# Attention's rotation, values, scaling and waits rearranged in a two-feed-forward block on one core

## The chip, the core and the metric

The kernel runs on one core of one Trainium2 chip. The metric is device time in microseconds (us). Three runs of the kernel before took 536.96, 537.87 and 534.38 us; the median is 536.96. The engines are named as the profile names them: PE is TensorE, PEld its weight loads, DVE VectorE, ACT the scalar engine, POOL GpSimd, SP the engine that issues most DMAs.

## The reference

A block of three parts, each on a layer-normalised input and added to the running x of 8 x 256 tokens by 128 channels, all in float32: half a mixture-of-experts feed-forward, an attention, and the same half feed-forward again. Only the attention is touched by the change. Scaling factors of 8 on Wq and Wk make its scores large.

```python
q = (x @ Wq).reshape(B, T, H, D).transpose(0, 2, 1, 3)      # 16 heads of 64
k = (x @ Wk).reshape(B, T, Hkv, D).transpose(0, 2, 1, 3)    # 4 key heads, each for 4 q heads
v = (x @ Wv).reshape(B, T, Hkv, D).transpose(0, 2, 1, 3)
q = _apply_rope(q, cos, sin); k = _apply_rope(k, cos, sin)
att = jnp.einsum('bhtd,bhsd->bhts', q, k) / math.sqrt(D)
att = jax.nn.softmax(jnp.where(mask, att, -jnp.inf), axis=-1)    # causal, T = 256
y = jnp.einsum('bhts,bhsd->bhtd', att, v)
return y.transpose(0, 2, 1, 3).reshape(B, T, H * D) @ Wo

x = x + 0.5 * _L0_ffn_ref(_layernorm(x, axis=-1), ...)
x = x + _L0_attn_ref(_layernorm(x, axis=-1), ...)
x = x + 0.5 * _L0_ffn_ref(_layernorm(x, axis=-1), ...)
```

## The kernel before

Each engine has its own instruction queue, written out by hand, and takes it in order; semaphores, whose names tell what is done, tie the queues. The attention takes its eight batches in turn, each in eight steps; a step p handles a pair of heads that lie in one 128-row tile, and the eight pairs p of a batch make its 16 heads. Batches 1 to 6 run in a loop that holds two of them; batch 0 (`first`) and batch 7 (`last`) are written out around it, with a prologue ahead and a tail behind.

TensorE's step p is a pipeline over pairs (lines by the profile's numbers). `qk` (L652, L655) writes the scores of pair p: q and keys lie channel-major, 64 rows a head, in qT and kT. The first head's scores always go to bank 0, the second's to bank 1 or 3 in turn. `p_transposes` (L664) turns the probabilities of the pair before, one head at a time, into bank 4 or 5; causally a head has three blocks of 128. `q_proj` (L637) projects four heads of q in every odd step, into bank 2. `inverse_rows` (L673) transposes the widened inverses of the row sums of pair p - 2 into the right half of bank 6, and `pv` (L686) multiplies that pair's probabilities with the values into the left half. `kv_proj` (L622) in steps 1 and 2 projects keys and values of 128 tokens of the next batch with tokens on the partitions, and `k_transposes` (L629) in steps 4 and 6 turns the rotated keys channel-major; both go through bank 2 too. `o_proj` (L698) adds pair p - 3 to the output in bank 7.

Bank 2 is shared: `use` counts its uses in order, `s_proj` is raised by each write and `s_pcopy` by each copy out of it, and a writer waits for `s_pcopy` of all uses ahead of its own.

VectorE subtracts the causal mask and takes the row maxima (`row_max`, L1239 and L1242), inverts row sums (L1223), copies keys and values out of bank 2 (L1212, L1217), multiplies raw q by cosines (L1197), adds the sines' part (L1204) and scales y by the inverse rows (`scale_y`, L1232). That last instruction also carries the wait for the next step's scores and for the exponentials that free the score buffers. The scalar engine takes the exponentials (L862, L864), copies transposed probabilities (L871), inverse rows (L877) and raw q (L853). GpSimd multiplies the swapped q by sines (L373), rotates keys in five instructions for each 128 tokens (L360 to L367), and widens the inverses of a pair to 256 columns (L382). SP issues four DMAs for each group of q, which swap the halves of its heads.

## Time and profile before

| | before |
|---|---|
| median of three runs | 536.96 us (534.38 to 537.87) |
| the profiled execution's own time | 534.21 us |
| its span, first to last instruction | 532.3 us |
| busy: PE, DVE, ACT, POOL | 444.7, 332.2, 316.1, 199.0 us |
| mean granted clock of TensorE | 0.907 of full speed |

The page's part on slices shows the three parts of the block: the first feed-forward up to about 118 us, attention from there to some 427 us, and the second feed-forward. In the table by slices the digits of PE are 9 all through the attention's middle.
### The profile page before, as it was taken

The page shows a single profiled execution, that of the slowest core. Times are in us where ns is not written, and L with a number is a line of the kernel's source. Part 1 is how long each engine was busy: PE and PEld are TensorE (multiplying, and loading weights), DVE is VectorE, ACT ScalarE, POOL GpSimd, SP SyncE. Part 2 cuts the span into 40 slices and gives each one's busy share as a digit, 9 for nine tenths or more (in the row PEclk, how much of TensorE's full clock was granted, in tenths as well). Part 3 has the DMA queues.
Part 4 walks back from the last instruction along what each step waited for, and adds up shares of the span by engine and source line. Part 5 has one row for each costly group of instructions (what it writes and reads, how often), then busy time and mean ns, then how long its engine had stood idle before and what let it go on. Part 6 is the DMA issues. An engine that isn't in the chain of part 4 may idle for free.

```text
span 532.3 us, 11203 instructions
## 1 busy us (share of the span) xinstructions
PE 444.7 (84%) x3248; PEld 309.9 (58%) x3248; DVE 332.2 (62%) x1424; ACT 316.1 (59%) x999; POOL 199.0 (37%) x250
## 2 busy tenths in 40 slices
PE   0935799985699999999999999999999565579996
PEld 0734667652356666666676766666675445367763
DVE  4778576654666565565665656556566387676663
ACT  1547433321278778787787877877888462833331
POOL 2004774003064372643644536336232000677300
PEclk9965699995589999999999999999999895579998
DMA  8951322000111111111101010110100021122102
GB/s 266 411 154 40 82 75 53 1 1 1 25 36 41 31 31 31 30 39 26 35 24 40 20 41 20 39 40 20 40 22 20 2 80 40 48 79 75 39 1 80
DMA packets 24066, 29.04 MB, mean 55 GB/s; under 512 B 7888, under 2 KB 18256, under 8 KB 23760
## 3 DMA queue, kind: packets, MB, share of 16 engines
q1 hardware_dynamic: 20800, 21.41, 14.1%
q0 software_dynamic: 3072, 6.30, 4.5%
q10 hardware_dynamic: 144, 0.76, 0.4%
q8 instruction: 20, 0.33, 0.3%
q14 instruction: 30, 0.25, 0.2%
HBM read 15.87 MB, written 4.19 MB: 38 GB/s over the span
## 4 chain that ended last, share of the span: by engine, by line
PE 67%; DVE 12%; ACT 6%; issue 6%; POOL 5%; DMA 3%; DVEq 0%; ACTq 0%; SPq 0%; POOLq 0%
PE bank L573 12%; PE bank L686 9%; PE bank L664 8%; PE bank L655 5%; PE bank L637 5%; PE bank L652 5%; PE bank L698 5%; POOL bufB L348 5%; PE bank L622 4%; PE bank L673 4%; DVE bufB L1232 3%; PE bank L560 2%; PE bank L536 2%; PE bank L472 2%; DVE xn L966 2%
## 5 line engine op out<-in xcount | busy, mean ns | idle before, releaser
L348 POOL DMA_INDIRECT bufB<-gather_table,token_u x64 | 65.1, 1017 | 95.4 <-DVE token_u L1052 76.8
L871 ACT COPY bufB<-bank 128x384 f32<-128x384 f32 x128 | 61.4, 479 | 46.4 <-PE bank L664 36.3
L1232 DVE TENSOR_TENSOR bufB<-bank,bufB 128x256 f32<-128x256 f32 x64 | 27.2, 424 | 91.7 <-PE bank L655 81.8
L382 POOL TENSOR_TENSOR inv_wide<-rinv,const 128x256 f32<-128x256 f32 x64 | 48.9, 765 | 79.0 <-DVE rinv L1223 77.9
L664 PE MATMUL bank<-const,bufC 128*128 128x128 f32 x384 | 68.7, 288 | 0.0
L373 POOL TENSOR_TENSOR bufA<-bufA,const 128x512 f32<-128x512 f32 x32 | 43.4, 1358 | 59.2 <-DMA bufA<-bufA 59.2
L573 PE MATMUL bank<-bufA,bufB 128*128 128x512 bf16 (+1 forms) x384 | 64.7, 326 | 0.0
L864 ACT ACTIVATE bufC<-bufB,nmax 128x256 f32<-128x256 f32 x128 | 63.9, 499 | 0.0
L664 PEld LDWEIGHTS bank<-const,bufC 128*128 128x128 f32 x384 | 41.8, 141 | 34.8 <-issue 28.2
L862 ACT ACTIVATE bufC<-bufB,nmax 128x128 f32<-128x128 f32 x128 | 52.1, 407 | 11.7 <-DVE nmax L1242 11.2
L1242 DVE CUSTOM_DVE_ANT_0 bufB<-bank,const 128x256 f32<-128x256 f32 x128 | 53.6, 419 | 0.0
L573 PEld LDWEIGHTS bank<-bufA,bufB 128*128 128x128 bf16 x384 | 37.6, 98 | 24.7
L655 PE MATMUL bank<-bufC,bufA 64*128 64x256 f32 x256 | 39.4, 385 | 0.0
L698 PE MATMUL bank<-wo,bufB 128*128 128x128 f32 x256 | 39.2, 276 | 0.0
L1239 DVE CUSTOM_DVE_ANT_0 bufB<-bank,const 128x128 f32<-128x128 f32 x128 | 35.3, 276 | 4.5 <-PE bank L655 4.3
L637 PE MATMUL bank<-xnT,wq 128*128 (+1 forms) x128 | 35.8, 405 | 1.3 <-DVE hT L1212 0.8
L430 PE MATMUL bank<-const,xn 128*128 128x128 f32 x48 | 11.7, 394 | 27.3 <-DVE xn L966 27.3
L698 PEld LDWEIGHTS bank<-wo,bufB 128*128 128x128 f32 x256 | 33.6, 192 | 0.3 <-issue 0.3
L673 PE MATMUL bank<-const,inv_wide 128*128 128x128 f32 x128 | 25.8, 284 | 9.5 <-DVE bufB L1232 9.5
L652 PE MATMUL bank<-bufC,bufA 64*128 64x128 f32 x256 | 32.1, 328 | 0.7 <-DVE nmax L1242 0.7
L1106 DVE TENSOR_TENSOR hidden<-hg,bank 64x256 f32<-64x256 f32 x32 | 13.4, 418 | 29.4 <-ACT hg L824 29.1
L686 PE MATMUL bank<-bufB,bufC 128*64 128x256 f32 (+1 forms) x256 | 28.6, 345 | 0.0
(138 smaller groups left out, 906.7 us busy)
## 6 DMA issues: line engine op xcount, KB each, us to landing
bufA<-bufA SPq DMA_DIRECT2D x128, 64.0 KB, 2.0
w_gu<-gate_up_dram SPq DMA_DIRECT2D x1, 4096.0 KB, 12.7
w_down<-down_dram SPq DMA_DIRECT2D x1, 2048.0 KB, 17.6
gather_table<-xn SPq DMA_DIRECT2D x2, 1024.0 KB, 10.9
x<-x_dram SPq DMA_DIRECT2D x4, 256.0 KB, 6.4
gather_table<-wdense SPq DMA_DIRECT2D x2, 512.0 KB, 4.2
bufB<-gather_table,token_u POOLq DMA_INDIRECT x64, 2.7
const<-shape_constants_dram ACTq DMA_DIRECT2D x1, 741.5 KB, 5.1
```

The source lines that it names most:

```text
L348: nc.gpsimd.indirect_dma_start(out=rows[:, j, :], out_offset=None, in_=table, in_offset=bass.IndirectOffsetOnAxis(ap=token_u[:, j:j + 1], ...
L573: last = mm(bank[NEAR_BANK[b]][:, 0:cols.stop - cols.start], yw[:, 4 * c + q, part, :], near_onehot[:, c % 2, q, cols], start=(c == 0 and ...
L637: last = mm(bank[2][:, k * T:(k + 1) * T], wq[:, 4 * g + 2 * k:4 * g + 2 * k + 2, :].rearrange("p h d -> p (h d)"), xs, start=True, stop=True)
L652: mm(banks[k][:, 0:P], qT[halves[k], p, 0:P], kT[halves[k], slot, p // 4, 0:P], start=True, stop=True)
L655: last = mm(banks[k][:, P:3 * P], qT[halves[k], p, P:T], kT[halves[k], slot, p // 4, :], start=True, stop=True)
L664: last = nc.tensor.transpose(bank[4 + h % 2][:, t * P:(t + 1) * P], pr[:, h % 4, t * P:(t + 1) * P], ident)
L686: last = mm(o[:, 0:T] if kt == 0 else o[:, P:T], kvn[slot][:, kt, G * D + g * D:G * D + (g + 1) * D], pt[:, 0:T] if kt == 0 else pt[:, T:3 ...
L698: last = mm(bank[7][:, j * C:(j + 1) * C], yT[:, q, j * P:(j + 1) * P], wo[:, q, :], start=(q == 0 and j == 0), stop=(q == PAIR - 1 and j ...
L862: nc.scalar.activation(pr[:, r, 0:P], sm[:, k, 0:P], ACT.Exp, bias=nmax[:, k, 0:1], scale=-1.0, accum_out=sums[:, 0:1])
L864: nc.scalar.activation(pr[:, r, P:3 * P], sm[:, k, P:3 * P], ACT.Exp, bias=nmax[:, k, 1:2], scale=-1.0, accum_out=sums[:, 1:2]).then_inc(s ...
L871: nc.scalar.copy(pT[:, h % 4, :], bank[4 + h % 2][:, 0:3 * P]).then_inc(s_pt, 1)
L1242: vec.tensor_tensor_reduce(out=sm[:, k, P:3 * P], in0=s[:, P:3 * P], in1=causal, scale=-0.125, scalar=3e38, op0=ALU.add, op1=ALU.min, accu ...
```

## The change

Four things are done otherwise in the attention, and the feed-forwards are left as they are.

Values and scaling go by four heads, two pairs: `pv` writes pair 2q into the left half and pair 2q + 1 into the right half of bank 6, in odd steps, and `scale_y` scales 512 columns at once. Inverse rows of two pairs, four transposes, go through bank 2 as a use of their own ("r0" to "r3") and are copied out by the scalar engine, 512 columns at once. In odd steps they come first in TensorE's queue; `qk` comes behind the first probability transposes; the projection comes last.

Keys are projected channel-major like a group of q, 256 tokens at once, and rotated by the same path; the key transposes and the token-major rotation are gone. Values are a projection of their own.

The rotation: VectorE copies the raw projection out of bank 2 (`s_raw` lets the swap go) and multiplies it from bank 2 by cosines straight into qT or kT (`s_pcopy` frees the bank). GpSimd multiplies the swapped halves by sines and adds them. GpSimd also copies x for the value projection.

The wait for the next scores and exponentials is carried by a one-element fill (`scores_ready`) at the end of VectorE's step.

```diff
-        yT = attn(PAIR * T).rearrange("p (j t) -> p j t", t=T)
-        pT = attn(4 * 3 * P).rearrange("p (k t) -> p k t", t=3 * P)
+        yT = attn(4 * T).rearrange("p (j t) -> p j t", t=T)
+        pT = attn(8 * 3 * P).rearrange("p (k t) -> p k t", t=3 * P)
         sm = attn(2 * 3 * P).rearrange("p (k t) -> p k t", t=3 * P)
-        kd = attn(TPB * G * D).rearrange("p (j n) -> p j n", j=TPB)
-        inv_rows = attn(2 * T).rearrange("p (k t) -> p k t", t=T)
+        inv_rows = attn(2 * 2 * T).rearrange("p (k t) -> p k t", t=2 * T)
...
+        QUAD = PAIR // 2
+        PROLOGUE = ("k", "v", "q0", "q1")
+        BODY = ("q2", "r3", "k", "q3", "r0", "v", "q0", "r1", "q1", "r2")
+        BODY_LAST = ("q2", "r3", "q3", "r0", "r1", "r2", "r3")
...
+        PROJ_STEP = {0: "q2", 1: "k", 2: "q3", 3: "v", 4: "q0", 6: "q1"}
...
+            def add_sines(b, half, odd, name, k_slot, first=False, last=False):
+                r = raw_slot(odd, name, last)
+                wait(pool, s_swap[r], swaps(half, odd, name, last))
+                nc.gpsimd.tensor_tensor(q_swap[:, r, :, :], q_swap[:, r, :, :],
+                                        sin_q.unsqueeze(1).to_broadcast([P, 2, T]), ALU.mult).then_inc(s_sin, 1)
+                n = item(b, name, last) + 1
+                wait(pool, s_sin, n)
+                wait(pool, s_pcopy, use(b, name, first, last) + 1)
+                out = rotated(name, k_slot)
+                nc.gpsimd.tensor_tensor(out, out, q_swap[:, r, :, :], ALU.add).then_inc(s_rot, 1)
...
+                add_sines(b, half, odd, "q2", None, first, last)
+                widen(b, 1, 0)
                 if not last:
-                    sines(b + 1, 0)
-                widen(b, 6)
+                    add_sines(b, half, odd, "k", 1 - odd)
+                widen(b, 2, 0 if first else use(b, "r3", last=last) + 1)
+                add_sines(b, half, odd, "q3", None, last=last)
+                widen(b, 3, 0)
+                widen(b, 4, use(b, "r0", last=last) + 1)
+                if not last:
+                    add_sines(b, half, odd, "q0", None)
+                widen(b, 5, 0)
+                widen(b, 6, use(b, "r1", last=last) + 1)
+                if not last:
+                    add_sines(b, half, odd, "q1", None)
...
+            def v_proj(b, use_at):
...
+                for j in range(TPB):
+                    last = mm(bank[2][:, j * G * D:(j + 1) * G * D], xb[:, j * P:(j + 1) * P], wkv[:, G * D:],
+                              start=True, stop=True)
...
+                    last = mm(bank[2][:, k * T:(k + 1) * T], w[:, k * P:(k + 1) * P], xs, start=True, stop=True)
...
+            def inverse_rows(b, q, use_at):
+                wait(pe, s_wide, b * PAIR + (2 * q + 2))
+                wait(pe, s_pcopy, use_at)
+                for i in range(2):
+                    for j in range(TPB):
+                        last = nc.tensor.transpose(bank[2][:, (i * TPB + j) * P:(i * TPB + j + 1) * P],
+                                                   inv_wide[:, q % 2, i, j, :, :].rearrange("p k d -> p (k d)"), ident)
+                last.then_inc(s_proj, 1)
+            def pv(b, q, slot):
+                wait(pe, s_pt, b * H + (4 * q + 4))
+                wait(pe, s_y, b * QUAD + q)
+                for i in range(2):
+                    for kt in range(TPB):
+                        for k in range(2):
+                            g = 2 * (q % QUAD // 2) + k
+                            o = bank[6][k * D:(k + 1) * D, i * T:(i + 1) * T]
+                            pt = pT[:, (4 * q + 2 * i + k) % 8, :]
+                            last = mm(o if kt == 0 else o[:, P:T], v[:, slot, kt, g * D:(g + 1) * D],
+                                      pt[:, 0:T] if kt == 0 else pt[:, T:3 * P],
+                                      start=(kt == 0), stop=(kt == TPB - 1))
+                last.then_inc(s_pv, 1)
...
+                    has_t = (p >= 1 or not first) and (p < 1 or not tail)
+                    q = (p - 3) // 2
+                    if p % 2 == 1 and (q >= 0 or not first):
+                        inverse_rows(b, q, TAIL_R3 if tail else use(b, f"r{q % 4}", last=last))
+                    if has_t:
+                        p_transposes(b, 2 * p - 2)
                     if not tail:
-                        qk(b, p, slot, first)
-                    if (p >= 1 or not first) and (p < 1 or not tail):
-                        p_transposes(b, 2 * p - 2)
-                    if not tail and p in Q_STEP and not (last and p > 3):
-                        nb, g = Q_STEP[p]
-                        q_proj(b + nb, g, use(b, f"q{g}", last))
-                    if (p >= 2 or not first) and (p < 2 or not tail):
-                        inverse_rows(b, p - 2)
-                        pv(b, p - 2, slot if p >= 2 else 1 - slot)
-                    if not tail and not last:
-                        if p in (1, 2):
-                            kv_proj(b + 1, p - 1, use(b, f"kv{p - 1}"))
-                        if p in (4, 6):
-                            k_transposes(b + 1, p // 2 - 2, use(b, f"kT{p // 2 - 2}"))
-                    if (p >= 1 or not first) and (p < 1 or not tail):
+                        qk(b, p, slot, first, last)
+                    if p % 2 == 1 and (q >= 0 or not first):
+                        pv(b, q, slot if q >= 0 else 1 - slot)
+                    if p % 2 == 0 and (p >= 4 or not first):
+                        o_proj(b, p - 4)
+                        o_proj(b, p - 3)
+                    if has_t:
                         p_transposes(b, 2 * p - 1)
-                    if p >= 3 or not first:
-                        o_proj(b, p - 3)
+                    if not tail and p in PROJ_STEP and (not last or PROJ_STEP[p] in ("q2", "q3")):
+                        project(b, PROJ_STEP[p], first, last)
...
+                def copy_inverse(b, q, use_at):
+                    wait(act, s_proj, use_at + 1)
+                    wait(act, s_y, b * QUAD + (q - 1))
+                    nc.scalar.copy(inv_rows[:, q % 2, :], bank[2][:, :]).then_inc(s_pcopy, 1)
...
+                def copy_and_cosines(b, odd, name, k_slot, first=False, last=False):
+                    n = item(b, name, last)
+                    r = raw_slot(odd, name, last)
+                    wait(dve, s_proj, use(b, name, first, last) + 1)
+                    wait(dve, s_rot, n - 1)
+                    vec.tensor_copy(q_raw[:, r, :, :].rearrange("p k t -> p (k t)"), bank[2][:, :]).then_inc(s_raw, 1)
+                    out = kT[:, k_slot, :, :] if name == "k" else qT[:, 2 * int(name[1]):2 * int(name[1]) + 2, :]
+                    vec.tensor_tensor(out, bank[2][:, :].rearrange("p (k t) -> p k t", t=T),
+                                      cos_q.unsqueeze(1).to_broadcast([P, 2, T]), ALU.mult).then_inc(s_pcopy, 1)
+                def copy_v(b, slot):
+                    wait(dve, s_proj, use(b, "v") + 1)
+                    vec.tensor_copy(v[:, slot, :, :].rearrange("p j n -> p (j n)"), bank[2][:, :]).then_inc(s_pcopy, 1)
+                def scores_ready(next_scores):
+                    wait(dve, s_qk, next_scores + 1)
+                    wait(dve, s_exp, next_scores * 2 - 1)
+                    vec.memset(scores_here[:, :], 0.0)
...
-                def scale_y(b, p, next_scores=None):
-                    wait(dve, s_pv, b * PAIR + (p + 1))
-                    wait(dve, s_rb, b * PAIR + (p + 1))
-                    if next_scores is not None:
-                        wait(dve, s_qk, next_scores + 1)
-                        wait(dve, s_exp, next_scores * 2 - 1)
-                    vec.tensor_tensor(yT[:, p % PAIR, :], bank[6][:, 0:T], inv_rows[:, p % 2, :], ALU.mult)\
+                def scale_y(b, q, use_at):
+                    wait(dve, s_pv, b * QUAD + (q + 1))
+                    wait(dve, s_pcopy, use_at + 1)
+                    vec.tensor_tensor(yT[:, 2 * q % 4:2 * q % 4 + 2, :], bank[6][:, :].rearrange("p (i t) -> p i t", t=T),
+                                      inv_rows[:, q % 2, :].rearrange("p (i t) -> p i t", t=T), ALU.mult)\
                         .then_inc(s_y, 1)
...
+                    if p % 2 == 1 and (q >= 0 or not first):
+                        scale_y(b, q, use(b, f"r{q % 4}", last=last))
+                    if name == "v":
+                        copy_v(b, 1 - odd)
+                    elif name is not None:
+                        copy_and_cosines(b, odd, name, 1 - odd, first, last)
+                    if not (last and p == PAIR - 1):
+                        scores_ready(b * PAIR + (p + 1))
...
```

TensorE's queue in the middle of a batch. Before, around the q projection of step 3 of batch 0 (L664 transposes probabilities, L637 projects q, L673 transposes inverses, L686 multiplies values):

```order
L664 MATMUL bank<-const,bufC 128x128 [waits pT,exp]
L664 MATMUL bank<-const,bufC 128x128 x2
L637 MATMUL bank<-xnT,wq 128x256 [waits projection_copied]
L637 MATMUL bank<-xnT,wq 128x256
L673 MATMUL bank<-const,inv_wide 128x128 [waits yT,inverse_widened]
L673 MATMUL bank<-const,inv_wide 128x128
L686 MATMUL bank<-bufB,hT 64x256 [waits pT]
L686 MATMUL bank<-bufB,hT 64x256
L686 MATMUL bank<-bufB,hT 64x128 x2
L664 MATMUL bank<-const,bufC 128x128 [waits pT,exp]
L664 MATMUL bank<-const,bufC 128x128 x2
L698 MATMUL bank<-wo,bufB 128x128 [waits yT]
```

Now, from the end of step 2 into step 3 (L691 transposes probabilities, L655 projects q3, L701 transposes inverses, L679 and L682 are the scores):

```order
L691 MATMUL bank<-const,bufC 128x128 [waits pT,exp]
L691 MATMUL bank<-const,bufC 128x128 x2
L655 MATMUL bank<-xnT,wq 128x256 [waits projection_copied]
L655 MATMUL bank<-xnT,wq 128x256
L701 MATMUL bank<-const,bufC 128x128 [waits projection_copied,inverse_widened]
L701 MATMUL bank<-const,bufC 128x128 x3
L691 MATMUL bank<-const,bufC 128x128 [waits pT,exp]
L691 MATMUL bank<-const,bufC 128x128 x2
L679 MATMUL bank<-bufC,bufA 128x128 [waits row_max]
L679 MATMUL bank<-bufC,bufA 128x128
L682 MATMUL bank<-bufC,bufA 128x256 x2
L715 MATMUL bank<-bufB,hT 64x256 [waits pT]
```

The inverse rows stand right behind the projection, now four of them, with a wait for the projection's copy; values and one group of probability transposes no longer stand between.

VectorE's queue. Before, step 0 of a batch in the loop (L1239 and L1242 are the row maximum, L1197 the cosines, L1232 the scaling of y, L261 waits whose counts stand in registers):

```order
L1242 ISA bufB,nmax<-bank,const 128x256
L1242 ISA nmax 128x1
L261 ISA
L1197 TENSOR_TENSOR bufA<-bufA,const 128x512 [waits projection_copied]
L261 ISA
L261 REGISTER_ALU [waits inverse_rows,y_psum]
L261 ISA [waits scores_psum]
L1232 TENSOR_TENSOR bufB<-bank,bufB 128x256 [waits exp]
L1239 ISA bufB,nmax<-bank,const 128x128
```

Now, the end of step 2 (L1206 is the raw copy, L1208 the cosines, L1220 the fill, L255 waits and counts in registers):

```order
L1242 ISA bufB,nmax<-bank,const 128x256
L1242 ISA nmax 128x1
L255 REGISTER_ALU
L255 REGISTER_ALU [waits projection_psum]
L1206 COPY bufA<-bank 128x512 [waits rotated]
L1208 TENSOR_TENSOR bufA<-bank,const 128x512
L255 REGISTER_ALU
L255 ISA [waits scores_psum]
L1220 MEMSET scores_here 1x1 [waits exp]
L1239 ISA bufB,nmax<-bank,const 128x128
```

The scaling of y no longer stands in this step, two instructions read the projection's bank instead of one reading its copy, and the wait for scores sits on the fill.

## Rows read from the trace of the kernel before

**Rows 1.** The page's chain that ended last: shares of the span by engine.
```profile
PE 67%; DVE 12%; ACT 6%; issue 6%; POOL 5%; DMA 3%; DVEq 0%; ACTq 0%; SPq 0%; POOLq 0%
```

**Rows 2.** Table by stretches: its length, busy us (count) per engine, clock, DMA, GB/s.
```profile
133.00:150.00 17.00, 11.65 (x42) 7.61 (x43) 10.10 (x41) 7.23 (x20) 2.54 (x3) 0.50 0.13 31
...
165.00:420.00 255.00, 240.10 (x1830) 166.05 (x1828) 154.86 (x712) 200.09 (x692) 114.11 (x149) 1.00 0.13 30
```

**Rows 3.** Timeline, TensorE, two steps: start, us, engine, line, out<-in, count, idle before.
```profile
254.87 0.49 PE L652 MATMUL bank<-bufC,bufA 64*128 64x128 f32 x4
...
255.72 0.55 PE L664 MATMUL bank<-const,bufC 128*128 128x128 f32 x3
256.52 0.41 PE L673 MATMUL bank<-const,inv_wide 128*128 128x128 f32 x2 [0.25 <-DVE bufB L1232]
256.85 0.87 PE L686 MATMUL bank<-bufB,bufC 128*64 128x256 f32 x8
257.66 1.12 PE L622 MATMUL bank<-wkv,xb 128*128 128x512 f32 x2
258.62 0.49 PE L664 MATMUL bank<-const,bufC 128*128 128x128 f32 x3
258.95 0.61 PE L698 MATMUL bank<-wo,bufB 128*128 128x128 f32 x4
259.49 0.49 PE L652 MATMUL bank<-bufC,bufA 64*128 64x128 f32 x4
...
260.34 0.55 PE L664 MATMUL bank<-const,bufC 128*128 128x128 f32 x3
260.73 1.03 PE L637 MATMUL bank<-xnT,wq 128*128 x4
261.59 0.38 PE L673 MATMUL bank<-const,inv_wide 128*128 128x128 f32 x2
```

**Rows 4.** Timeline, TensorE: L622 of the same step, three batches after.
```profile
360.54 1.12 PE L622 MATMUL bank<-wkv,xb 128*128 128x512 f32 x2
```

**Rows 5.** Timeline, all engines: the prologue's two key-value projections and their copies.
```profile
126.19 0.69 DVE L1212 COPY hT<-bank 128x512 f32<-128x512 f32 x1 [4.89 <-PE bank L622]
...
127.02 2.04 PE L622 MATMUL bank<-wkv,xb 128*128 128x512 f32 x2 [0.88 <-DVE hT L1212]
...
129.11 0.69 DVE L1212 COPY hT<-bank 128x512 f32<-128x512 f32 x1 [2.23 <-PE bank L622]
129.72 0.86 DVE L945 BATCH_NORM_STATS2 stats<-x 128x6 f32<-128x128 f32 x4
```

**Rows 6.** Groups by line, VectorE, attention: busy us, mean ns, idle before: cosines.
```profile
L1197 DVE TENSOR_TENSOR bufA<-bufA,const 128x512 f32<-128x512 f32 x32 | 24.0, 751 | 0.0
```

**Rows 7.** Timeline, all engines: from scores to the next probability transposes.
```profile
241.25 0.60 PE L655 MATMUL bank<-bufC,bufA 64*128 64x256 f32 x4
...
242.09 0.42 DVE L1232 TENSOR_TENSOR bufB<-bank,bufB 128x256 f32<-128x256 f32 x1 [1.39 <-PE bank L655]
...
242.44 0.28 DVE L1239 CUSTOM_DVE_ANT_0 bufB<-bank,const 128x128 f32<-128x128 f32 x1
...
243.10 0.40 ACT L862 ACTIVATE bufC<-bufB,nmax 128x128 f32<-128x128 f32 x1 [0.26 <-DVE nmax L1242]
...
244.15 0.55 PE L664 MATMUL bank<-const,bufC 128*128 128x128 f32 x3
```

**Rows 8.** Timeline, all engines: a raw copy of q and the sines after its swap.
```profile
235.73 0.56 ACT L853 COPY bufA<-bank 128x512 f32<-128x512 f32 x1
...
240.23 1.27 POOL L373 TENSOR_TENSOR bufA<-bufA,const 128x512 f32<-128x512 f32 x1 [0.41 <-DMA bufA<-bufA]
```

**Rows 9.** Groups by line, GpSimd, attention: widening, and the add of 256 columns.
```profile
L382 POOL TENSOR_TENSOR inv_wide<-rinv,const 128x256 f32<-128x256 f32 x64 | 48.9, 765 | 79.0 <-DVE rinv L1223 77.9 <-PE bank L673 1.0
...
L367 POOL TENSOR_TENSOR bufB<-bufC 128x256 f32<-128x256 f32 x16 | 12.0, 750 | 2.2 <-POOL bufC L362 1.3 <-PE bank L637 0.6
```

**Rows 10.** Timeline, TensorE, first feed-forward: idle, then down projections.
```profile
66.77 1.16 PE L560 MATMUL bank<-w_down,hT 128*128 128x128 f32 x8 [1.29 <-ACT hT L819]
```

More of the change, by code:

```diff
@@ L306, in store_table, with swap_halves @@
                 sp.dma_start(table_v[:, :, C:ROW], wdense[:, :, :]).then_inc(s_tab, 16)
-            def swap_halves(b, g, copied):
-                wait(sp, s_pcopy, copied)
+            def swap_halves(slot, copied):
+                wait(sp, s_raw, copied)
                 for h in range(4):
@@ L370, in sines, with rotated @@
-            def sines(b, g):
-                wait(pool, s_swap[g % 2], (b * 2 + (g // 2 + 1)) * 64)
-                nc.gpsimd.tensor_tensor(q_swap[:, g % 2, :, :], q_swap[:, g % 2, :, :],
-                                        sin_q.unsqueeze(1).to_broadcast([P, 2, T]), ALU.mult).then_inc(s_qsin, 1)
-            def widen(b, p):
+            def rotated(name, slot):
+                if name == "k":
+                    return kT[:, slot, :, :]
+                g = int(name[1])
+                return qT[:, 2 * g:2 * g + 2, :]
@@ L378, in widen @@
+            def widen(b, p, free):
+                q = p // 2 % 2
                 wait(pool, s_rinv, b * PAIR + (p + 1))
-                wait(pool, s_rtr, b * PAIR + (p - 1))
+                if p % 2 == 0:
+                    wait(pool, s_proj, free)
                 inverse = rinv[:, p % 4, :, :].rearrange("p k j -> p j k").unsqueeze(3).to_broadcast([P, TPB, 2, D])
                 one = ones_col.unsqueeze(2).unsqueeze(3).to_broadcast([P, TPB, 2, D])
-                nc.gpsimd.tensor_tensor(inv_wide[:, p % 2, :, :, :], inverse, one, ALU.mult).then_inc(s_wide, 1)
@@ L384, in attention_batch, with copy_x @@
-            def attention_batch(b, slot, last=False, first=False):
-                sines(b, 1)
+                nc.gpsimd.tensor_tensor(inv_wide[:, q, p % 2, :, :, :], inverse, one, ALU.mult).then_inc(s_wide, 1)
+            def copy_x(b):
+                src = xnT[:, b * T:(b + 1) * T] if isinstance(b, int) else xnT[:, bass.ds(b * T, T)]
+                nc.gpsimd.tensor_copy(xb[:, :], src).then_inc(s_xb, 1)
+            def attention_batch(b, half, odd, last=False, first=False):
                 if not first:
-                    widen(b, -1)
-                widen(b, 0)
+                    widen(b, -1, 0)
@@ L409, in _ @@
             pool.wait_ge(s_done, 1)
[L410 to L413 removed]
+            pool.wait_ge(s_xnT, 5)
+            copy_x(0)
+            for name in ("k", "q0", "q1"):
+                add_sines(-1, 0, None, name, 0)
+            attention_batch(0, 0, 0, first=True)
             with pool.Fori(0, B // 2 - 1) as it:
[L415 to L418 removed]
+                attention_batch(it * 2 + 1, it, 1)
+                attention_batch(it * 2 + 2, it + 1, 0)
+            attention_batch(B - 1, B // 2 - 1, 1, last=True)
+            widen(B, -1, 0)
             gather(1)
@@ L693, in o_proj @@
                 q = p % PAIR
[L694 removed]
+                wait(pe, s_y, b * QUAD + (p // 2 + 1))
                 if p == 0:
@@ L841, in attention @@
             def attention():
-                def copy_x(b, projected):
-                    wait(act, s_proj, projected)
-                    src = xnT[:, b * T:(b + 1) * T] if isinstance(b, int) else xnT[:, bass.ds(b * T, T)]
-                    nc.scalar.copy(xb[:, :], src).then_inc(s_xb, 1)
-                def copy_q(b, g, use_at):
-                    wait(act, s_proj, use_at + 1)
-                    wait(act, s_qrot, b * QG + (g - 1))
-                    wait(act, s_swap[g % 2], (b * 2 + g // 2) * 64)
-                    nc.scalar.copy(q_raw[:, g % 2, :, :].rearrange("p k t -> p (k t)"), bank[2][:, :])\
-                        .then_inc(s_pcopy, 1)
                 def exps(b, h):
@@ L1269, in early_statistics, with attention_step @@
                         variance(tiles)
-                def attention_step(b, p, slot, first=False, last=False):
-                    P_next = b * PAIR + (p + 1)
-                    if first and p < 3:
-                        dve.wait_ge(s_qk, p + 1)
-                        wait(dve, s_exp, 2 * p - 1)
+                def attention_step(b, p, odd, first=False, last=False):
+                    if first and p == 0:
+                        dve.wait_ge(s_qk, 1)
                     row_max(b, 2 * p)
```

269 lines of the change are left out of this document (91 added, 178 removed).

## The prediction

> **What bounds the kernel now.** I read the chain of work that ended last first: two thirds of it is TensorE [rows 1]. Then the table by stretches: from 165 to 420 us, the attention's steady part, TensorE is busy 240.10 of 255 us at a granted clock of 1.00, VectorE 154.86 and GpSimd 114.11 [rows 2]. So attention runs at the pace of TensorE's own instruction stream, and what counts is work added to or taken from that stream and time in which it stands.
>
> TensorE's timeline gives the price of each piece, as the distance from its start to the next start where nothing is waited for [rows 3]: the four score matmuls of a pair of heads 0.85 (254.87 to 255.72), three transposes of probabilities 0.39 (260.34 to 260.73), two transposes of widened inverses 0.33 (256.52 to 256.85), the value matmuls of a pair 0.81 (256.85 to 257.66), one projection of keys and values 0.96, one output projection 0.54, one q projection 0.86. A batch of eight steps has 8 x 0.85 + 16 x 0.39 + 8 x 0.33 + 8 x 0.81 + 8 x 0.54 + 2 x 0.96 + 4 x 0.86, and two pairs of key transposes, which I price as the inverse's pair, 0.33: together 32.5 us. The key-value projection of step 2 comes back three batches later, 257.66 to 360.54: 34.3 us each [rows 3, 4]. So TensorE stands about 1.8 us in each batch; the row with "0.25 <-DVE bufB L1232" is one of these waits, where the transposed inverse must wait until VectorE has scaled the pair before [rows 3].
>
> **The change, part by part.**
>
> *Work that leaves TensorE.* The key transposes go (2 x 0.33); two key-value projections (1.92) become one projection of keys and one of values, of two 256-column matmuls each like q's (2 x 0.86 = 1.72). That is 0.9 us a batch, in the seven batches that prepare a next one: **-6**. All other matmuls stay in number and size; they only change places.
>
> *Waits that leave.* Values of two pairs now fill all of bank 6, inverse rows lie in bank 2, and the scores' wait sits on a one-element fill, so the scaling of y no longer stands behind the next scores. The 1.8 us of standing go, in eight batches: **-14**.
>
> *A wait that comes.* In the new order the q projection is the last thing that TensorE does in an even step, and the four transposes of inverse rows are the first in the odd step, into the same bank 2; they wait until the projection has been copied out (`s_pcopy`). What raises that count is VectorE's second instruction on it, the multiply by cosines, after the raw copy. TensorE takes its instructions in order, so everything behind stands too: transposes, scores, values. Nothing hides it. Before, the scalar engine's copy of q had inverse rows, values and transposes (other banks) beside it.
>
> Its price: the prologue of the kernel before does the same with one instruction [rows 5]. The first key projection's copy starts at 126.19, lasts 0.69, ends at 126.88, and the next projection starts at 127.02 after 0.88 of idle: 0.19 of handing over around 0.69. Behind such a copy VectorE's next instruction starts after 0.61 (129.11 to 129.72). Nearest to the cosines' multiply is the multiply of today, 0.75 [rows 6]; with a bank as source I take the copy's 0.69. Idle is then 0.19 + 0.61 + 0.69 = 1.49. The idle counts from the modelled end of the projection, which lies 0.16 behind the point where the next matmul would have begun (257.66 + 1.12 against 258.62) [rows 3], so the loss is **1.65**. Lower end: 1.49, if that 0.16 isn't lost; upper end 1.83, with 0.75 for the multiply and 0.12 more for handing over (two thirds of the 0.19 again).
>
> How often: in a full batch four times (after q2, q3, q0, q1); in batch 0 three times, as its first odd step has no inverse rows; in the last twice, as only q2 and q3 are projected there. 3 + 6 x 4 + 2 = 29. 29 x 1.65 = **+48**.
>
> *Probability transposes ahead of scores.* They need the exponentials of the scores of the step before. From the start of the last score matmuls to the transposes in a step of today: scores end 241.85, row maximum starts 242.44 (after a scaling of 0.35, which goes), exponentials 243.10, transposes 244.15 [rows 7]: 2.3, without the scaling 2.0. Beside it TensorE has, after an odd step's scores, values of two pairs (1.6) and three transposes (0.39), in half of these steps a projection too; after an even step's, two output projections (1.08), transposes, projection and then the new wait. So only odd steps 5 and 7 lack about 0.1: 2 x 0.12 x 8 = **+2**, from 0 to 6 (0.4 each, if handing over doubles).
>
> *GpSimd* takes over x's copy and the sum of cosines and sines, and keys are rotated like q, with one more group of four DMAs. Its queue is in order, and the widening of the odd pair stands behind a rotation. From a projection's end: handing over and copy 0.88, then the swap, 3.94 from a copy's end to the sines (236.29 to 240.23), sines 1.27 [rows 8], an add of 512 columns as twice that of 256, 1.50, widening 0.77 [rows 9]: 8.4 us. The transposes that need it come one pair of steps later, after the new wait: a batch takes 32.5 - 0.9 + 4 x 1.65 + 0.24 = 38.4, a pair 9.6, plus 1.65 makes 11.25. There are 2.9 us to spare; I cost it at nothing, and if this cover is gone the inverse rows wait longer.
>
> *Scalar engine* loses copies; VectorE's copies lie after the row maxima, where it idles today (154.86 of 255 us busy [rows 2]). *Prologue and end*: the prologue loses the key transposes and their copies, the end does the values of two pairs after the last inverse (0.81 more, twice that at the low clock) but gets the last probabilities sooner. I take 0, between -3 and +3.
>
> **Sum**: -6 - 14 + 48 + 2 = +30 on the profiled execution's own 534.2, its span of 532.3 and 1.9 around it: **564 us**. That execution was 2.8 under the median of the runs shown (536.96), which would carry the sum to 567.
>
> **The rivals.**
> 1. *TensorE does not stand in odd steps* (the other side). It would be so if the bank were free by the time it gets there. The point where it decides: 20 us of savings less 2 for the exponentials, over 29 waits, 0.62 each; under that the change is not slower. At none it is 564 - 48 = 516. For it: VectorE is idle at the projection's end. Against: a single copy alone cost 0.88 [rows 5], and the order has nothing between projection and transposes. 0.05. A wait near 0.6, thus no change: 0.04.
> 2. *The rotation comes late*: from 2.9 us more than walked above, inverse rows wait for the widening. For it: the add and the swap's landing are priced from other places; against: GpSimd is busy 114 of 255 us [rows 2]. At one us a wait 564 + 29 = 593. 0.07.
> 3. *The change does not do what it says*, and the waits for VectorE stay in another place (values for the scaling of the pairs before): 564 + 14 = 578. 0.06; that scaling is two steps old by then.
> 4. *The clock falls.* TensorE stands 1.65 of 9.6 us. Rows show the clock at 0.50 from 133 to 150 with 11.65 of 17 us busy [rows 2], but eight passes of down projections right after 1.29 of idle in 1.16 [rows 10], the pace of the output projections' four in 0.61 [rows 3]. At the lower level all through attention, 31.6 us of stream would double in eight batches: 564 + 253 = 817. 0.02. The Trainium skill (TensorE: Matmul & The Clock Gate, "Part 1: The HAM clock gate") says that the clock follows how busy the engine has recently been, so new idle could lower it; by that rule this rival's time is the result, and the trace so far shows a wait of this length at the full level.
>
> **The numbers.** Forecast 0.76. Ends: the wait 29 x (1.49 to 1.83), -5 to +5; exponentials -2 to +4; prologue and end -3 to +3; the median's 3 above. That makes 553 to 580 with all of one sign at once. With the third rival in it, and part of the second, the range of 551 to 580 leaves out the others, under 2 in 10. A measurement of this kernel tells about 1% from no change. Faster 0.05, within that 0.04, slower 0.91.
>
> **What would show it.** In the changed kernel's waits of TensorE the inverse rows' transposes should stand first, put down to VectorE's cosines, about 1.5 us each some 29 times; the same instruction should return after 38 us a batch, the clock stay at 1.00, and VectorE's scaling of y lose its wait for scores. If the inverse rows wait for GpSimd instead, rival 2 holds; if TensorE's idle is under 0.6 in odd steps, my price of the hand-over is wrong; if probability transposes wait for exponentials by more than 0.4, that chain is longer than walked.

## The result, and the profile after

The changed kernel takes 557.28 us (median of 4, 555.92 to 559.14), beside 535.67 us for the kernel before in the same session (4 runs, 534.01 to 537.87): a ratio of **1.040, interval 1.035 to 1.046**. It is slower, as forecast, inside the range, and 1.2% under the 564 us given. The profiled execution of the changed kernel is the one of 555.92 us with a span of 553.8; against the 532.3 before that is +21.5, where the sum had +30.

First the page of the changed kernel: the chain of work that ended last by engine, and in 40 slices TensorE's busy tenths and granted clock.

```profile
PE 61%; DVE 13%; issue 12%; POOL 7%; ACT 4%; DMA 3%; SPq 0%; DVEq 0%; POOLq 0%
...
PE   0965899964778787878787878787879684679996
PEclk9965799985799999999999999999999867579998
```

TensorE's share of the chain fell from 67% to 61% and "issue" rose from 6% to 12% [rows 1]. In the attention's slices TensorE is busy seven to eight tenths at an unreduced clock: it stands, and it isn't slowed. The same stretch of 255 us as in [rows 2], with the columns named there:

```profile
165.00:420.00 255.00, 214.17 (x1720) 156.20 (x1721) 142.15 (x673) 163.48 (x580) 119.87 (x129) 1.00 0.15 36
```

TensorE is busy 214.17 us, 26 less than before, at 1.00. What it waited for, from 140 to 436 us (engine, line, what it waited for: us in total, times, longest):

```profile
PE bank L701 <- DVE bufA L1208: 43.7, 29, 2.5
PE bank L701 <- POOL bufC L395: 1.2, 1, 1.2
...
PE bank L691 <- ACT bufC L880: 0.9, 2, 0.4
...
PE bank L727 <- DVE bufB L1231: 0.3, 1, 0.3
```

L701 is the inverse rows' transposes, L1208 the multiply by cosines, L395 the widening, L691 the probabilities' transposes, L727 the output projection, L1231 the scaling of y. One line carries nearly everything, 29 times. The timeline of TensorE over the better part of a batch, and the same value projection (L646) one batch later. L655 is a q projection here, L679 and L682 the scores, L715 the values; `...` stands for rows left out:

```profile
270.46 1.03 PE L646 MATMUL bank<-wkv,xb 128*128 128x256 f32 x4
...
272.60 1.16 PE L727 MATMUL bank<-wo,bufB 128*128 128x128 f32 x8
273.60 0.49 PE L691 MATMUL bank<-const,bufC 128*128 128x128 f32 x3
273.92 1.03 PE L655 MATMUL bank<-xnT,wq 128*128 x4
276.42 0.66 PE L701 MATMUL bank<-const,bufC 128*128 128x128 f32 x4 [1.47 <-DVE bufA L1208]
276.91 0.49 PE L691 MATMUL bank<-const,bufC 128*128 128x128 f32 x3
...
278.19 1.52 PE L715 MATMUL bank<-bufB,hT 128*64 128x256 f32 x16
279.64 1.11 PE L691 MATMUL bank<-const,bufC 128*128 128x128 f32 x6
280.68 0.49 PE L679 MATMUL bank<-bufC,bufA 64*128 64x128 f32 x4
...
307.54 1.03 PE L646 MATMUL bank<-wkv,xb 128*128 128x256 f32 x4
```

At 273.92 the projection, then nothing, then at 276.42 the inverse rows' transposes with 1.47 us of idle put down to the cosines. What VectorE did meanwhile (L1206 is the raw copy, L1220 the fill):

```profile
275.08 0.69 DVE L1206 COPY bufA<-bank 128x512 f32<-128x512 f32 x1 [0.92 <-PE bank L655]
275.69 0.68 DVE L1208 TENSOR_TENSOR bufA<-bank,const 128x512 f32<-128x512 f32 x1
278.44 0.06 DVE L1220 MEMSET scores_here<- 1x1 f32 x1 [2.07 <-PE bank L682]
...
279.85 0.69 DVE L1231 TENSOR_TENSOR bufB<-bank,bufB 128x512 f32<-128x512 f32 x1
```

Copy and multiply fill the hand-over from end to end. VectorE was idle on both sides, so it wasn't busy elsewhere; and the scaling of y at 279.85 no longer waits for scores, since the one-element fill at 278.44 does.

### The profile page after: what moved, and what is told of

It is laid out like the page before. It is cut to its first block, busy times and chain, and to the rows that moved or that the text cites. A ratio compares the mean times of both kernels' runs of the same rounds, so it can differ in the third digit from the quotient of the medians.

```text
span 553.8 us, 10988 instructions
## 1 busy us (share of the span) xinstructions
PE 435.0 (79%) x3248; PEld 313.1 (57%) x3248; DVE 330.5 (60%) x1447; ACT 290.6 (52%) x927; POOL 210.9 (38%) x226
## 4 chain that ended last, share of the span: by engine, by line
PE 61%; DVE 13%; issue 12%; POOL 7%; ACT 4%; DMA 3%; SPq 0%; DVEq 0%; POOLq 0%
PE bank L596 11%; PE bank L691 8%; PE bank L715 8%; PE bank L727 6%; PE bank L655 5%; POOL bufB L363 5%; PE bank L682 4%; PE bank L679 4%; DVE bufA L1208 4%; PE bank L701 3%; PE bank L583 2%; PE bank L559 2%; PE bank L495 2%; DMA bufB<-gather_table,token_u 2%; DMA x<-x_dram 1%
## 5 line engine op out<-in xcount | busy, mean ns | idle before, releaser
L395 POOL TENSOR_TENSOR bufC<-rinv,const 128x256 f32<-128x256 f32 x64 | 39.2, 612 | 128.5 <-DVE rinv L1225 128.2
L691 PE MATMUL bank<-const,bufC 128*128 128x128 f32 x384 | 64.9, 280 | 1.4 <-ACT bufC L880 0.9
L596 PE MATMUL bank<-bufA,bufB 128*128 128x512 bf16 (+1 forms) x384 | 64.7, 326 | 0.0
L379 POOL TENSOR_TENSOR bufA<-bufA,const 128x512 f32<-128x512 f32 x40 | 51.1, 1277 | 34.4 <-DMA bufA<-bufA 34.4
L701 PE MATMUL bank<-const,bufC 128*128 128x128 f32 x128 | 21.2, 290 | 44.9 <-DVE bufA L1208 43.7
L1242 DVE CUSTOM_DVE_ANT_0 bufB<-bank,const 128x256 f32<-128x256 f32 x128 | 53.7, 420 | 0.0
L691 PEld LDWEIGHTS bank<-const,bufC 128*128 128x128 f32 x384 | 43.8, 141 | 12.8 <-issue 7.7
L1206 DVE COPY bufA<-bank 128x512 f32<-128x512 f32 x40 | 27.7, 692 | 38.2 <-PE bank L655 35.3
L715 PE MATMUL bank<-bufB,hT 128*64 128x256 f32 (+1 forms) x512 | 49.4, 336 | 0.0
L1239 DVE CUSTOM_DVE_ANT_0 bufB<-bank,const 128x128 f32<-128x128 f32 x128 | 35.4, 277 | 20.3 <-issue 18.4
L701 PEld LDWEIGHTS bank<-const,bufC 128*128 128x128 f32 x128 | 13.8, 143 | 56.9 <-DVE bufA L1208 44.9
L1220 DVE MEMSET scores_here<- 1x1 f32 x63 | 3.7, 59 | 69.5 <-PE bank L682 68.4
L715 PEld LDWEIGHTS bank<-bufB,hT 128*64 128x64 f32 x512 | 32.2, 138 | 20.1 <-ACT bufB L887 10.0
L385 POOL TENSOR_TENSOR bufA<-bufA 128x512 f32<-128x512 f32 x32 | 40.7, 1271 | 4.5 <-POOL bufA L379 3.9
L893 ACT COPY bufB<-bank 128x512 f32<-128x512 f32 x32 | 18.8, 586 | 40.7 <-PE bank L701 40.7
L682 PE MATMUL bank<-bufC,bufA 64*128 64x256 f32 x256 | 38.5, 377 | 0.0
L727 PE MATMUL bank<-wo,bufB 128*128 128x128 f32 x256 | 37.8, 292 | 0.3 <-DVE bufB L1231 0.3
```

The lines of the kernel that those rows point to most:

```text
L379: nc.gpsimd.tensor_tensor(q_swap[:, r, :, :], q_swap[:, r, :, :], sin_q.unsqueeze(1).to_broadcast([P, 2, T]), ALU.mult).then_inc(s_sin, 1)
L596: last = mm(bank[NEAR_BANK[b]][:, 0:cols.stop - cols.start], yw[:, 4 * c + q, part, :], near_onehot[:, c % 2, q, cols], start=(c == 0 and ...
L682: last_mm = mm(banks[k][:, P:3 * P], qT[halves[k], p, P:T], kT[halves[k], slot, p // 4, :], start=True, stop=True)
L691: last = nc.tensor.transpose(bank[4 + h % 2][:, t * P:(t + 1) * P], pr[:, h % 4, t * P:(t + 1) * P], ident)
L701: last = nc.tensor.transpose(bank[2][:, (i * TPB + j) * P:(i * TPB + j + 1) * P], inv_wide[:, q % 2, i, j, :, :].rearrange("p k d -> p (k ...
L715: last = mm(o if kt == 0 else o[:, P:T], v[:, slot, kt, g * D:(g + 1) * D], pt[:, 0:T] if kt == 0 else pt[:, T:3 * P], start=(kt == 0), st ...
```

## The experiments

The theory: the changed kernel is slower because the inverse rows stand right behind a projection into the same bank, and for nothing else; the rest of the change saves time. Its rivals: the chain of exponentials, the rotation on GpSimd, the grouping of pairs, the moved wait for scores. Two baselines ran beside these kernels: 534.78 and 534.19 us for the kernel before. The differences below are to 557.28, where nothing else is said.

**Inverse rows behind the scores.** In TensorE's odd step the inverse rows move behind the scores, and the scalar engine's copy of them moves likewise (not shown here); no work is added or removed.

```
-                    if p % 2 == 1 and (q >= 0 or not first):
-                        inverse_rows(b, q, ...)
                     if has_t:
                         p_transposes(b, 2 * p - 2)
                     if not tail:
                         qk(b, p, slot, first, last)
+                    if p % 2 == 1 and (q >= 0 or not first):
+                        inverse_rows(b, q, ...)
                     if p % 2 == 1 and (q >= 0 or not first):
                         pv(b, q, slot if q >= 0 else 1 - slot)
 ...
```

> In odd steps the transposes of inverse rows come behind the first probability transposes and the scores, and their copy on the scalar engine behind the first exponentials. Theory (TensorE's standing for bank 2 is the whole loss, and nothing lies behind it): 0.42 + 0.86 us of other work run beside VectorE's two instructions, the standing falls from 1.47 to about 0.2 us, 29 x 1.28 = 37 us go, 557.3 becomes about 520, a batch 32.0 instead of 37.1 us. Rival (another chain, exponentials or GpSimd's widening, has only been hidden behind that standing): TensorE stands elsewhere, and the time stays above 540.

Measured 519.92 us, ratio to the kernel before 0.974 (0.970 to 0.979): 37.4 less than the changed kernel, and faster than the one before. Its waits of TensorE and the place in its timeline:

```profile
PE bank L701 <- DVE bufA L1208: 8.3, 27, 0.8
```

```profile
274.81 0.60 PE L682 MATMUL bank<-bufC,bufA 64*128 64x256 f32 x4
275.70 0.65 PE L701 MATMUL bank<-const,bufC 128*128 128x128 f32 x4 [0.29 <-DVE bufA L1208]
276.29 1.52 PE L715 MATMUL bank<-bufB,hT 128*64 128x256 f32 x16
```

The wait is still 27 times there, 0.3 each: transposes and scores now cover the rest. Thus the place of four matmuls in an in-order queue decides the sign of the whole change.

**One more copy of the bank.** VectorE copies bank 2 a second time, into a buffer that nobody reads, between the raw copy and the cosines.

```
+                    vec.tensor_copy(v_extra[:, :], bank[2][:, :])
```

> VectorE copies the projection once more, into a buffer that nobody reads, between the raw copy and the cosines. Theory: the bank is held 0.61 us longer and TensorE stands 2.08 instead of 1.47 us, 29 times: +18 us, to 575. Rival (the standing is partly cover for another chain): under +6 us, to 563 at most.

Measured 596.11 us, 38.8 more, where 18 were expected. The standing at the bank grew as it should, from 1.47 to 2.07 in most places, which is 17.4 for 29 waits. It is 64.7 in all, 21.0 more (line numbers stand higher in this kernel: L702 for L701, L1210 for the cosines, L1241 for a row maximum).

```profile
PE bank L702 <- DVE bufA L1210: 64.7, 29, 4.2
...
271.08 0.29 DVE L1241 CUSTOM_DVE_ANT_0 bufB<-bank,const 128x128 f32<-128x128 f32 x1 [3.11 <-issue]
```

The other 4 us or so are in two waits of 4.16 and 3.98. Ahead of each VectorE itself stood for about 3 us and waited for nothing that the profile shows ("issue"), each time between two passes of its loop of two batches. The queue that loads instructions carries ten packets more than in the changed kernel, whose VectorE has no such stop there (packets, MB, share; the changed kernel first):

```profile
q14 instruction: 19, 0.16, 0.1%
q14 instruction: 29, 0.24, 0.1%
```

The same two stops stand in three kernels below (the extra copy again, the fill alone, the wait back on the scaling), each with ten packets more than the kernel that it was made from, and in no other. A longer loop whose instructions are loaded anew at each jump back would explain both; no run tests that.

The first scores come 2.4 us later here. The rest of the 38.8, some 15 us, lies in TensorE's clock. Its timeline, and one stretch of 2 us (the granted clock is the first of the last three figures):

```profile
231.11 1.11 PE L702 MATMUL bank<-const,bufC 128*128 128x128 f32 x4 [2.07 <-DVE bufA L1210]
...
242.81 0.66 PE L702 MATMUL bank<-const,bufC 128*128 128x128 f32 x4 [2.07 <-DVE bufA L1210]
```

```profile
232.00:234.00 2.00, 2.00 (x13) 1.39 (x11) 0.00 (x0) 1.06 (x2) 0.00 (x0) 0.50 0.29 71
```

The four transposes take 1.11 instead of 0.66 and the clock is at 0.50, the lower of its two levels (1.2 instead of 2.4 GHz), after a wait of 2.07; the same wait at 242.81 left it at the full level. Over the whole loop, in stretches of 2 us, the clock's shortfall amounts to some 35 us at the lower level. TensorE was busy in some 30 of them, at half its pace, so an estimate of the loss is 15 us. The Trainium skill (TensorE: Matmul & The Clock Gate, "Part 1: The HAM clock gate") has the clock follow how busy the engine has recently been; this trace agrees, with 0.50 behind a wait. So the size of the wait was right and two other losses had been left out: VectorE's two stops, and the forecast's fourth rival, here at a price of some 15 us and in another kernel.

**The bank freed by the raw copy.** The copy raises `s_pcopy`; the cosines read the copied q in SBUF, behind a wait for it, and raise the other count. The waits of SP and GpSimd are swapped to match (not shown here).

```
-   vec.tensor_copy(q_raw..., bank[2]).then_inc(s_raw, 1)
+   vec.tensor_copy(q_raw..., bank[2]).then_inc(s_pcopy, 1)
 ...
-   vec.tensor_tensor(out, bank[2]..., cos_q..., ALU.mult).then_inc(s_pcopy, 1)
+   wait(dve, s_pcopy, use(b, name, first, last) + 1)
+   vec.tensor_tensor(out, q_raw[:, r, :, :], cos_q..., ALU.mult).then_inc(s_raw, 1)
```

> The raw copy frees the bank, and the cosines multiply the copy in SBUF, behind a wait for it. Theory: the standing falls by the cosines' 0.61 us to 0.86 us: -18 us, to about 540. Rival: another chain takes its place, 550 or more.

Measured 543.77 us, ratio 1.016 (1.013 to 1.020), 13.5 less.

```profile
PE bank L701 <- DVE bufA L1206: 26.3, 28, 2.6
PE bank L701 <- POOL bufC L395: 3.0, 2, 1.9
```

```profile
237.00 0.65 PE L701 MATMUL bank<-const,bufC 128*128 128x128 f32 x4 [0.87 <-DVE bufA L1206]
```

The idle is 0.87 with one instruction in the hand-over, the 0.88 of [rows 5], beside 1.47 with two and 2.07 with three: 0.6 for each instruction of 128x512 on top of the first. In all the standing at the bank fell by 17.4 us, as expected. Of that the first scores take back 1.3 us by coming later, waits for the widening 1.8 more, and the clock an estimated 1.7: behind the 2.6 of the first batch it was at the lower level for some 3.4 us.

**The fill alone, in the kernel before.** The scaling of y is issued first; the waits for scores and exponentials stand behind it, on a one-element fill.

```
+                    vec.tensor_tensor(yT[:, p % PAIR, :], bank[6][:, 0:T], inv_rows..., ALU.mult).then_inc(s_y, 1)
                     if next_scores is not None:
                         wait(dve, s_qk, next_scores + 1)
                         wait(dve, s_exp, next_scores * 2 - 1)
-                    vec.tensor_tensor(yT[:, p % PAIR, :], bank[6][:, 0:T], inv_rows..., ALU.mult).then_inc(s_y, 1)
+                        vec.memset(scores_here[:, :], 0.0)
```

> The kernel before, with only the wait for scores and exponentials moved from the scaling of y to a one-element fill behind it. Theory (before, TensorE's waits for that scaling came from the scores' wait on it): the 32 waits named in the trace, 9.2 us and some 5 us of restart, go; a batch 34.3 becomes about 32.6 us and the time 535.7 becomes 521 to 525. Rival (inverse rows and values wait for something else at the same place): 533 or more.

Measured 525.8 us, ratio 0.982 (0.979 to 0.985), just above the 521 to 525 expected. Its TensorE at the place of [rows 3] (line numbers stand one higher):

```profile
255.56 0.55 PE L665 MATMUL bank<-const,bufC 128*128 128x128 f32 x3
255.95 0.38 PE L674 MATMUL bank<-const,inv_wide 128*128 128x128 f32 x2
```

The inverse's transposes follow after 0.39 where it was 0.80. From the first scores to the last probability transposes the kernel takes 264.1 us instead of 272.2. This one line of the change is worth 9 us, with no new order. Without VectorE's two stops it may be worth more (3.0 and 3.2 us here, 40 packets of instructions where the kernel before has 30): behind them TensorE waits 1.54 and 1.70 for row maxima, and after the second the clock was at 0.50 from 316 to 318.

**Pairs apart again.** In the changed kernel the second pair's values and the second output projection are issued behind the second transposes of the step.

```
-                        pv(b, q, ...)
+                        pv(b, q, ..., 0)
                     ...
                         o_proj(b, p - 4)
-                        o_proj(b, p - 3)
                     ...
                         p_transposes(b, 2 * p - 1)
+                        pv(b, q, ..., 1)
                     ...
+                        o_proj(b, p - 3)
```

> The changed kernel, with the values of the second pair and the second output projection put behind the second probability transposes, so that neither stands as one group of two pairs any more. Theory (a group of two pairs is shorter than two groups of one, 1.45 against 2 x 0.81 us for values and 0.99 against 2 x 0.54 for outputs, and this is what the forecast's sum lacked): 0.17 + 0.09 us a pair of steps come back, 32 x 0.26 = +8 us, to about 565. Rival (the groups were longer before for what they waited for, not for being two): within 2 us of 557.

Measured 562.45 us, 5.2 more, 6.0 in the span.

```profile
272.49 0.87 PE L716 MATMUL bank<-bufB,hT 128*64 128x256 f32 x8
273.29 0.55 PE L691 MATMUL bank<-const,bufC 128*128 128x128 f32 x3
273.77 0.87 PE L716 MATMUL bank<-bufB,hT 128*64 128x256 f32 x8
274.57 1.13 PE L646 MATMUL bank<-wkv,xb 128*128 128x256 f32 x4
275.54 0.49 PE L691 MATMUL bank<-const,bufC 128*128 128x128 f32 x3
...
276.82 0.71 PE L729 MATMUL bank<-wo,bufB 128*128 128x128 f32 x4
...
278.14 1.03 PE L655 MATMUL bank<-xnT,wq 128*128 x4
...
312.42 1.13 PE L646 MATMUL bank<-wkv,xb 128*128 128x256 f32 x4
```

Values and transposes take 2.08 (272.49 to 274.57); together it is the 1.45 from 278.19 to 279.64 of the changed kernel and 0.38 of transposes, 1.83: **0.25 more**. The projection behind them takes 0.97 (274.57 to 275.54), where it takes 0.86 in the changed kernel: 0.11 more. That is in steps 1 and 3. In steps 5 and 7 no projection follows and the wait for exponentials takes nearly all of the extra time up. The split output projection costs nothing (1.32 here from 276.82, and 1.32 there from 272.60). A batch takes 37.85 (274.57 to 312.42), where it took 37.08: 0.77 more, 6 in eight. By estimate some 1.7 of the measured 6.0 are the clock's, which fell behind the first batch's wait of 2.45 (some 3.4 us at the lower level). So the grouping of values saves 4 to 6 us.

**Both repairs.** Rows behind the scores and the bank freed by the copy, together; no further edit.

> Both edits together: inverse rows behind the scores, and the bank freed by the raw copy. Theory: the 0.29 us that TensorE still stands 27 times behind the scores (8.3 us) go, since the bank is free before it gets there: 519.9 becomes about 512. Rival (the swap and GpSimd's rotation, which had 2 us to spare, come late in a batch of 31 us): 518 or more, with TensorE waiting for GpSimd's widening.

Measured **515.94 us, ratio 0.966 (0.961 to 0.971)**, the best here. The same stretch as in [rows 2], cut at 390 since attention ends earlier:

```profile
165.00:390.00 225.00, 223.34 (x1803) 164.74 (x1803) 150.76 (x717) 171.03 (x618) 125.88 (x133) 1.00 0.17 40
```

TensorE is busy 223 of 225 us. It came out 4 us above the expectation, which started from the kernel with the rows behind the scores. Beside that one the standing for the bank fell from 8.3 to 0.4 us, as expected. But the first scores come 1.1 later, waits for exponentials make 3.7 where it had 2.0, and one wait of the value projection for the scalar engine, 1.3, is new: 4.1 together.

```profile
PE bank L691 <- ACT bufC L880: 3.7, 8, 1.1
PE bank L646 <- ACT bufB L893: 1.3, 1, 1.3
```

**Rows behind the scores, with the extra copy.** This was to tell the clock from other causes of what the extra copy cost beyond 18 us.

> Inverse rows behind the scores, and VectorE's extra copy ahead of the cosines. It tells what the extra copy's second 18 us in the changed kernel were. Theory (they were TensorE's clock, which fell after waits of 2.07 us): here the wait is 0.29 + 0.61 = 0.90 us, the clock stays at 1.00 from 165 to 390 us, and the copy costs 29 x 0.61 = 18 us, 520 becomes 538. Rival (the copy costs VectorE's queue or GpSimd as much again): 550 or more at an unbroken clock.

Measured 544.11 us, 24.2 over the kernel without the copy, where 18 were expected.

```profile
PE bank L702 <- DVE bufA L1210: 21.1, 27, 0.9
...
PE bank L692 <- ACT bufC L881: 8.5, 13, 2.7
```

```profile
251.09 0.29 DVE L1241 CUSTOM_DVE_ANT_0 bufB<-bank,const 128x128 f32<-128x128 f32 x1 [2.97 <-issue]
...
252.89 0.60 PE L692 MATMUL bank<-const,bufC 128*128 128x128 f32 x3 [2.71 <-ACT bufC L881]
...
255.00 1.11 PE L702 MATMUL bank<-const,bufC 128*128 128x128 f32 x4
```

Neither reading holds alone. Standing at the bank grew by 12.8 and stayed under 0.9 each, and behind such short waits the clock never fell; it fell twice, some 7 us at the lower level, each time behind a long wait for exponentials, this 2.71 and one of 2.66. Waits for exponentials take 6.5 us more than without the copy, and these two are most of it: ahead of each VectorE stood for 2.9 to 3.0 us between two passes of its loop, as above, and its row maxima and the exponentials came late. So the clock's falls stand behind long waits here too, and the edit brought more than a longer hand-over: 12.8 at the bank, 6.5 for exponentials, an estimated 3 of the clock and 1.7 by which the first scores come later make 24.

**The wait for scores back on the scaling.** In the changed kernel, `scale_y` waits for the next scores and exponentials again, ahead of the multiply.

```
+                    if next_scores is not None:
+                        wait(dve, s_qk, next_scores + 1)
+                        wait(dve, s_exp, next_scores * 2 - 1)
                     vec.tensor_tensor(yT..., bank[6]..., inv_rows..., ALU.mult).then_inc(s_y, 1)
```

> The changed kernel, with the wait for the next scores and exponentials put on the scaling of y again. Theory (with scaling by four heads the fill is needed, as the output projections come right behind the scores): VectorE scales 0.25 us behind the even step's scores for 0.69 us, TensorE stands about 1.0 us ahead of the output projections, 31 times: +31 us, to about 588. Rival (the fill saves only the 0.3 us by which row maxima come earlier): under 565.

Measured 593.15 us, 35.9 more.

```profile
PE bank L701 <- DVE bufA L1208: 47.8, 29, 3.5
PE bank L727 <- DVE bufB L1234: 28.5, 31, 1.3
```

The output projections now wait 31 times for the scaling, which they hardly did (0.3 in all). In the old order that wait cost 9 us, in the new one some 28 at the output projections, which come in the step right behind the scaling. The rest of the 36 is in part not the wait's: two waits of 3.5 at the bank, behind stops of VectorE of 3.4 between passes of its loop, add 4, and the clock, which fell behind both, some 3.

## Why the prediction was right, and where it was off

- **The wait that comes** (+48): right in place, number and size. 29 times; one idle is 1.47, forecast 1.49; from the projection at 273.92 to the transposes at 276.42 are 2.50, less the 0.86 of a projection 1.64, forecast 1.65. The price read off the prologue's single copy [rows 5] plus one instruction of VectorE's held, and moving the rows gave 37.4 us back with 0.3 of idle left each time.
- **Waits that leave** (-14): right in kind. The inverse's waits for the scaling, 9.5 us in the trace before, are gone (0.3 is left, at an output projection), and the fill alone gives 9. Of the rest the waits of the key-value projections for the scalar engine, 3.2 us in the trace before, have gone too.
- **"All other matmuls stay in number and size; they only change places"**: this step failed. The number is right, but the time of a matmul depends on its group and on what stands next to it. Values of two pairs take 1.45, not 2 x 0.81; four inverse transposes 0.49 (276.42 to 276.91), not 2 x 0.33; two output projections 1.00 (272.60 to 273.60), not 2 x 0.54. A batch has four of each: 4 x (0.17 + 0.17 + 0.08) = 1.7 us, some 13 in eight batches. It shows in the batch: 37.08 from one value projection to the next, less 4 x 1.64 leaves 30.5 of stream, forecast 31.8. Split values give 4 to 6 us of it back. The split output projections gave nothing back, so their 0.08 hangs on the neighbours. So does most of the inverse's 0.17: with the values behind them, as in the kernel before, four transposes take 0.59 (275.70 to 276.29, inverse rows behind the scores), only 0.07 under 2 x 0.33.
- **The exponentials** (+2): the term was too small. In steps 5 and 7 two groups of transposes take 1.04 (279.64 to 280.68) and 1.10, elsewhere 0.38 and 0.43: 0.23 and 0.29 more, 8 times each, about +4, within the bounds that were given.
- **Prologue and end** (0, from -3 to +3): missed by a little. First scores stand at 143.7, before at 144.0; from the last probability transposes to the end of the span are 119.8 us, before 116.1: +3.7. TensorE is busy 3.5 us more there, at a mean granted clock of 0.82 where it was 0.84. Nothing was run on that stretch.
- **GpSimd** (nothing): right; its add takes 1.27 where 1.50 was taken, and inverse rows wait for the widening once, 1.2 us. **The clock**: stayed at 1.00 in attention; not one of the 29 waits lowered it. One was 2.45 long, and in the kernel with pairs apart the same wait was followed by the lower level, so there the forecast had some luck.

With measured sizes: +48 for the wait, +4 for the exponentials, +3.4 for the ends; the stream and the old waits must then have given 34, which is 4.2 a batch: 1.8 of waits, 0.9 of work, 1.7 of grouping make 4.4. The forecast was 8 us high because the grouping (some 13) was left out and the end and the exponentials (5) were put too low; that the two partly cancel is luck. The bounds as listed there add up to 554 and 579, not 553 and 580, and nothing hangs on it.

What stays open: why a group of 16 matmuls costs less than two of eight, what lengthened the end, and what VectorE waited for between the passes of its loop.

## What to carry to other kernels

When one engine hands a bank to another and then needs it back as the next thing in its queue, it pays the whole hand-over, and the price can be read from any place in the trace where the same hand-over already stands alone, plus one instruction for each further reader that must finish. Look for work in the same queue that needs neither, and put it between; then let the first reader free the bank. And price a moved group as a group: two short groups put together are not twice one. Look also at what an edit brings besides what it is meant to change: an added instruction came with two stops of an engine and with a slower clock behind them.

## What the runs showed of the chip

The clock of TensorE reacted to single waits on a scale where I had not expected it. From the first inverse rows to the last probability transposes of attention every fall of the granted clock to its lower level stood behind a wait of TensorE of 1.70 us or more, but equal waits were not always followed by one. In the changed kernel 28 waits of 1.47 and one of 2.45 left it at 1.00; the same 2.45 in the kernel with pairs apart was followed by 0.50 from 158 to 160. With the extra copy 6 of 26 waits of 2.07 were followed by the lower level (1.11 and 0.66 for the same four transposes, above). All eight waits of 2.6 or more, in four kernels, were. In the kernel before with the fill alone one of 1.70 was and one of 1.54 was not. What else decides between two equal waits, these runs don't tell.

Lengthening 29 waits by 0.6, 17.4 us, thus cost 38.8: with it came some 15 of the clock, some 4 of VectorE's two stops, and 2.4 ahead of the first scores.
